# The first expert's products in high and low parts

### What does this kernel compute?

```python
xn = _layernorm(x, axis=-1)
x = x + attention(xn, Wq, Wkv_down, Wk_up, Wv_up, Wo) + experts(xn, router_w, router_b, w1, w2)
...
    kv_latent = x @ Wkv_down.T
    k = (kv_latent @ Wk_up.T).reshape(b, t, N_HEADS, HEAD_DIM)
    v = (kv_latent @ Wv_up.T).reshape(b, t, N_HEADS, HEAD_DIM)
...
    h = jax.nn.gelu(jnp.einsum('btd,edf->ebtf', x, w1), approximate=False)
    y = jnp.einsum('ebtf,efd->ebtd', h, w2)
    out = jnp.einsum('bte,ebtd->btd', gates[..., :E], y) + gates[..., E:] * x
```

### What does the change do?

Expert 0 uses `split3` for the same products as the others. ScalarE writes the high parts of its w1 (between the table load and q_hi), of its gelus, and of its w2; Pool writes x's high and low parts, the low parts of w1 and w2 of expert 0 and of three of its gelu chunks. VectorE's four instructions on x's parts are gone. On TensorE the latent products stand ahead of `up(0)` instead of behind it.

```diff
@@ -56,7 +56,7 @@
 
 def split_of(e, c):
 
-    return SPLIT.get(c) if e else None
+    return SPLIT.get(c)
 
 
 def lows_upto(e, c):
@@ -294,11 +294,11 @@
                 return nc.gpsimd.tensor_tensor(out, whole, high.bitcast(fp32), ALU.subtract)
 
             def split_w1(e):
-                pool.wait_ge(w1_hi_set, e)
+                pool.wait_ge(w1_hi_set, e + 1)
                 low(w1_lo[:, e % 2, :], w_f[:, e, 0:F], w1_hi[:, e % 2, :]).then_inc(w1_split, 1)
 
             def split_w2(e):
-                pool.wait_ge(w2_hi_set, e)
+                pool.wait_ge(w2_hi_set, e + 1)
                 low(w2_lo[:, e % 2, :], w_f[:, e, F:F + NSPLIT * 128], w2_hi[:, e % 2, :]).then_inc(w2_split, 1)
 
             def add_gated(e):
@@ -309,11 +309,17 @@
                     pool.wait_ge(res_in, 16)
                 nc.gpsimd.tensor_tensor(acc[:, :], acc[:, :], yg[:, e % 2, :], ALU.add).then_inc(yg_added, 1)
 
+            for piece in range(2):
+                pool.wait_ge(xf_set, piece + 1)
+                cols = X_PIECES[piece][0]
+                nc.gpsimd.tensor_copy(xhi[:, cols], xf[:, cols]).then_inc(xhi_set, 1)
+                pool.wait_ge(xhi_set, piece + 1)
+                low(xlo[:, cols], xf[:, cols], xhi[:, cols]).then_inc(xlo_set, 1)
+            split_w1(0)
             for e in range(E):
                 if e + 1 < E:
                     split_w1(e + 1)
-                if e:
-                    split_w2(e)
+                split_w2(e)
                 for c in range(FC):
                     if split_of(e, c) == "pool":
                         pool.wait_ge(gelu_done, FC * e + c + 1)
@@ -355,6 +361,8 @@
                 nc.scalar.copy(w1_hi[:, e % 2, :], w_f[:, e, 0:F]).then_inc(w1_hi_set, 1)
 
             def high_w2(e):
+                if e == 0:
+                    act.wait_ge(w2_first, 16)
                 if e >= 3:
                     act.wait_ge(down_done, e - 1)
                 nc.scalar.copy(w2_hi[:, e % 2, :], w_f[:, e, F:F + NSPLIT * 128]).then_inc(w2_hi_set, 1)
@@ -403,7 +411,7 @@
                 nc.scalar.activation(hf[:, e % 2, c, :], src, ACT.Gelu).then_inc(gelu_done, 1)
                 if c == 0 and e + 1 < E:
                     high_w1(e + 1)
-                if c == 1 and e:
+                if c == 1:
                     high_w2(e)
 
             whole_x(2)
@@ -411,6 +419,7 @@
             nc.scalar.copy(downT[:, :, :], psum[:, DOWN_T_BANK, 0:R].unsqueeze(1).to_broadcast([128, 2, R])).then_inc(
                 downT_set, 1)
             nc.scalar.preload_act_table_set("gelu_and_others")
+            high_w1(0)
             unit("q")
             for j in range(2):
                 act.wait_ge(latent_ready, j + 1)
@@ -491,16 +500,6 @@
 
             def low(out, whole, high):
                 return nc.vector.tensor_tensor(out, whole, high.bitcast(fp32), ALU.subtract)
-
-            def high_x(piece):
-                dve.wait_ge(xf_set, piece + 1)
-                cols = X_PIECES[piece][0]
-                nc.vector.tensor_copy(xhi[:, cols], xf[:, cols]).then_inc(xhi_set, 1)
-
-            def low_x(piece):
-                dve.wait_ge(xhi_set, piece + 1)
-                cols = X_PIECES[piece][0]
-                low(xlo[:, cols], xf[:, cols], xhi[:, cols]).then_inc(xlo_set, 1)
 
             moments(0)
             moments(1)
@@ -602,10 +601,6 @@
             route("second")
             unit("q")
             unit("gates")
-            high_x(0)
-            high_x(1)
-            low_x(0)
-            low_x(1)
             unit("k", 0)
             unit("k", 1)
             for s in range(3, S + FC):
@@ -687,29 +682,20 @@
 
             def up(s):
                 e, c = divmod(s, FC)
-                if s == 0:
-                    pe.wait_ge(w_in[0], 16)
-                elif c == 0:
-                    pe.wait_ge(w1_split, e)
-                    if e == 1:
+                if c == 0:
+                    pe.wait_ge(w1_split, e + 1)
+                    if e == 0:
                         pe.wait_ge(xlo_set, 2)
                 if s >= 2:
                     pe.wait_ge(gelu_done, s - 1)
                 w = slice(128 * c, 128 * c + 128)
-                if e == 0:
-                    nc.tensor.matmul(psum[:, UP[s % 2], :], w_f[:, 0, w], xf[:, 0:W], start=True,
-                                     stop=True).then_inc(up_done, 1)
-                    return
                 split3(psum[:, UP[s % 2], :], w1_hi[:, e % 2, w], w1_lo[:, e % 2, w], xhi[:, 0:W],
                        xlo[:, 0:W]).then_inc(up_done, 1)
 
             def down(s):
                 e, c = divmod(s, FC)
                 if c == 0:
-                    if e == 0:
-                        pe.wait_ge(w2_first, 16)
-                    else:
-                        pe.wait_ge(w2_split, e)
+                    pe.wait_ge(w2_split, e + 1)
                     if e == 1:
                         pe.wait_ge(gatesT_set, 1)
                     elif e == 5:
@@ -811,8 +797,8 @@
             turn_x(2)
             pe.wait_ge(kvw_in, 32)
             nc.tensor.transpose(psum[:, DOWN_T_BANK, 0:R], kvw[0:R, 0:D], ident[0:R, 0:R]).then_inc(downT_ready, 1)
+            unit("latent")
             up(0)
-            unit("latent")
             up(1)
             unit("gates")
             unit("k")
```

### Where does the old version spend its time?

One profiled execution on the slowest core, in us unless ns is written; L12 is line 12 of the kernel. 1 busy time (PEld: TensorE's weight loads), 2 busy tenths in 40 slices (PEclk: granted clock), 3 DMA queues, 4 the chain that ended last, 5 costly groups with the idle time before them and its releaser, 6 DMA issues.

```text
span 117.5 us, 1610 instructions; the slowest of 8 cores (116.4 to 117.5 us)
## 1 busy us (share of the span) xinstructions
PE 112.2 (95%) x555; PEld 61.0 (52%) x555; DVE 88.8 (76%) x100; ACT 81.4 (69%) x128; POOL 56.0 (48%) x52
## 2 busy tenths in 40 slices
PE   6998999999999999999999999989999999999990
PEld 6863334554675757666566565653343433243350
DVE  0646886247977987888878788837999999989941
ACT  4337997593764847648466576379989989899440
POOL 2000042429599899999999999992000000000000
PEclk9999999999999999999999999999999999999999
DMA  3796045059999899963798000000000000000002
GB/s 78 119 218 257 0 138 150 35 166 276 323 416 283 244 250 227 269 173 89 168 218 200 29 0 3 0 0 11 0 0 0 0 0 0 6 0 0 0 0 89
DMA packets 5832, 13.03 MB, mean 111 GB/s; under 512 B 1340, under 2 KB 2304, under 8 KB 5824
## 3 DMA queue, kind: packets, MB, share of 16 engines
q1 hardware_dynamic: 5536, 12.66, 39.2%
q10 hardware_dynamic: 288, 0.26, 0.6%
HBM read 7.87 MB, written 0.28 MB: 69 GB/s over the span
## 4 chain that ended last, share of the span: by engine, by line
PE 84%; DMA 5%; DVE 5%; ACT 3%; SPq 1%; issue 1%
PE psum L804 15%; PE psum L841 13%; PE psum L215 11%; PE psum L217 9%; PE psum L216 9%; PE psum L726 8%; PE psum L782 6%; DMA x<-x_dram 5%; PE psum L700 3%; PE psum L855 2%; DVE halfmax L566 2%; PE psum L864 2%; PE psum L767 2%; PE psum L756 2%; PE psum L745 1%; DVE k_lo L493 1%
## 5 line engine op out<-in xcount | busy, mean ns | idle before, releaser
L566 DVE TENSOR_REDUCE halfmax<-psum 128x4 f32<-128x2048 f32 x16 | 36.7, 2293 | 9.8 <-PE psum L782 9.7
L454 ACT ACTIVATE P<-psum 128x1024 f32<-128x1024 f32 x32 | 30.7, 1029 | 4.0 <-PE psum L804 3.7
L294 POOL TENSOR_TENSOR w_lo<-w_f,w_hi 128x512 fp32r<-128x512 f32 (+1 forms) x14 | 16.7, 1208 | 23.1 <-ACT w_hi L355 19.8
L294 POOL TENSOR_TENSOR h_lo<-hf,h_hi 128x512 fp32r<-128x512 f32 x21 | 26.4, 1293 | 0.0
L635 DVE TENSOR_TENSOR sums<-sums,P 128x2048 f32<-128x2048 f32 (+1 forms) x12 | 25.3, 2114 | 1.3 <-ACT P L454 0.3
L403 ACT ACTIVATE hf<-psum 128x512 f32<-128x512 f32 x32 | 19.2, 601 | 6.1 <-PE psum L217 5.4
L402 ACT ACTIVATE h_hi<-psum 128x512 fp32r<-128x512 f32 x21 | 12.6, 602 | 11.9 <-PE psum L217 11.9
L804 PE MATMUL psum<-qst,kst 97*128 97x512 f32 x64 | 19.5, 424 | 0.2 <-ACT P L454 0.2
L804 PEld LDWEIGHTS psum<-qst,kst 97*128 97x128 f32 x64 | 10.8, 188 | 13.4 <-ACT P L454 9.8
L841 PE MATMUL psum<-P,v 128*32 128x512 f32 x128 | 16.8, 603 | 0.0
L215 PE MATMUL psum<-xhi,w_lo 128*128 128x512 f32 x28 | 14.4, 514 | 0.0
(11 more groups left out here) (95 smaller groups left out, 120.5 us busy)
## 6 DMA issues: line engine op xcount, KB each, us to landing
w_f<-w_dram SPq DMA_DIRECT2D x7, 512.0 KB, 7.1
kst<-k_hi SPq DMA_DIRECT2D x16, 128.0 KB, 2.7
gbc<-gates_d SPq DMA_DIRECT2D x2, 768.0 KB, 11.8
qst<-q_hi SPq DMA_DIRECT2D x16, 64.0 KB, 3.4
kst<-k_lo SPq DMA_DIRECT2D x8, 128.0 KB, 2.7
w_f<-w_dram SPq DMA_DIRECT2D x2, 256.0 KB, 6.3
gbc<-gates_d SPq DMA_DIRECT2D x1, 512.0 KB, 9.6
qst<-q_lo SPq DMA_DIRECT2D x8, 64.0 KB, 3.2
```

The costliest lines, as they stand in the source:

```text
L294: return nc.gpsimd.tensor_tensor(out, whole, high.bitcast(fp32), ALU.subtract)
L454: nc.scalar.activation(P[i % PB][:, 2 * pair:2 * pair + 2, :], psum[:, bank:bank + 2, :], ACT.Exp, scale=SCALE).then_inc(drained, 1)
L566: nc.vector.reduce_max(halfmax[:, g, kh, :, qt], psum[:, AUX:AUX + HG, :], AX.X).then_inc(aux_read, 1)
```

### How fast was the old version?

| | before |
|---|---|
| median of 3 runs | 120.05 us (119.31 to 120.11) |
| profiled execution | 119.38 us, span 117.5 us |
| spans of the 8 cores | 116.4 to 117.5 us |
| TensorE (PE) busy | 112.2 us, 95% of the span |
| VectorE (DVE) busy | 88.8 us, 76% |
| ScalarE (ACT) busy | 81.4 us, 69% |
| GpSimd (POOL) busy | 56.0 us, 48% |
| chain that ended last | PE 84%, DMA 5%, DVE 5%, ACT 3% |
| TensorE's fp32 up products of expert 0 (L700), 10 to 50 us | 8 records for 4 products, mean 618 ns |
| ScalarE's h_hi (L402), 10 to 50 us | 12, mean 603 ns |
| ScalarE's high part of w2 (L360), 10 to 50 us | 4, mean 521 ns |
| VectorE's xhi and xlo, 16.17 us on | 0.48 and 0.74 us |
| granted TensorE clock | 1.0 in every 10 us stretch up to 80 us |

### What was expected?

The prediction took the product for v to wait on a chain through ScalarE, ending in VectorE's second k_lo. Its terms, 1.8 + 0.5 - 0.3 = 2.0 us of delay, led to 122.0 us, range 120.9 to 123.3.

### Faster or slower?

The kernel now needs 1.7% more time.

The changed kernel took 122.1 us (median of 5 runs, 121.27 to 122.28) beside 119.62 us of the kernel before (5 runs); the ratio is 1.0173, 95% interval 1.0144 to 1.0201. The profiled execution of after took 121.27 us.

The account below looks back on a forecast made before the run.

Parts of the forecast that it names:

- ScalarE's added passes: Ahead of the second k_hi: five new passes, 3.0 us, of which 1.8 us on the chain after gap and overlaps.
- The wait of the first gelu for Pool and TensorE: First gelu starts at 16.1 to 16.8 us, 0.4 to 1.1 us after ScalarE is free; 0.5 in the sum.
- Two down products behind v: Last two of expert 0's seven shorter products, the only ones that count; they save 0.3 us.
- The other five shorter products: Four up and one down product ahead of v, 0.15 us shorter each, in the shadow of the wait, so not counted.
- the delay is passed on to the end: Behind v TensorE and Pool are nearly full, so the 2.0 us delay reaches the end.
- the rival in which the waits on the row maxima absorb it: Between 26 and 35 us waits absorb the delay, shorter products stay: 119.3 us; no separate chance given.
- the chain ahead of v: Around 13 to 23 us TensorE works behind a ScalarE chain; v starts when the second k_lo ends at 21.2 us.
- The predicted sum of 2.0 us: Added passes 1.8, plus first gelu's wait 0.5, less shorter down products 0.3 us.

Follow-up runs that it names:

- with fillers: Three small matmuls of ones, result unused, added ahead of the latent to the changed kernel with w1's high part by Pool; ratio 1.0203 to the kernel before.

### Why was the prediction right, and where it was not?

The prediction was 122.0 us, slower, and the kernel took 122.1. The main cause is the one it named: splitting the first expert puts five ScalarE passes and one Pool pass ahead of the second k_hi, on which the product for v and all behind it wait. From ScalarE's table load, just ahead of the changed stretch, v starts 2.22 us later and the last addition into the output 1.94 us later; on cores at full clock the span grew from 117.1 to 119.0 us. With the moves (x's parts on Pool, the latent ahead of the first up product) and expert 0's up products alone split, v came 1.56 us later than before, the last addition 1.63; with the moves and its down products alone split, 1.10 and 0.84. With the moves alone, 0.55 and 0.59. So on a core at full clock it is the split work and not the moves that makes most of the 2 us, and at the end it is the split up products more than the down products: 1.04 us beyond the moves, against 0.25.

Point by point:

- ScalarE's added passes were put at 1.8 us on the chain. High w1 took 0.63. From the start of the first gelu's work to v it was 21.24 - 15.22 = 6.02 us before and 23.34 - 16.25 = 7.09 after, 1.07 more: three h_hi (0.60, 0.50 and 0.49) and w2's 0.40, less the gap of 0.67 that was filled and about 0.2 by which two older passes shortened, as they now follow another closely. Together 1.7. A pass of 0.60 us took 0.49 to 0.50 of the chain behind another. The Trainium skill, page ScalarE: Activation LUTs, section What ACT_TABLE_LOAD costs, states an overlap of about 93 ns for back-to-back activations; these rows agree, with 0.10 to 0.11 us.
- The wait of the first gelu for Pool and TensorE was put at 0.4 to 1.1 us, 0.5 in the sum. Measured: 0.51. Pool's low part took 1.26 us and not the 2.02 that its first one took before.
- Two down products behind v were to give back 0.3 us. Measured: 2.22 - 1.94 = 0.28; with the down products alone split 1.10 - 0.84 = 0.26, and with them left in fp32 nothing (1.56 at v, 1.63 at the end). The other five shorter products gave nothing in the whole change, since TensorE waited 0.45 us for k_lo ahead of v all the same.
- That the delay is passed on to the end held, and the rival in which the waits on the row maxima absorb it did not happen.

Where it went wrong: it let the chain ahead of v run through ScalarE only, and took the moved latent for free. In the kernel before, the chain is on TensorE from 10.35 us until the third gelu starts, at 18.43. With the moves alone, TensorE idles 0.73 us ahead of the latent, where the first up product had stood, and then has both up products in front of k; the third gelu waits 0.89 us for it, and v comes 0.55 us later. In the whole change this is hidden, since ScalarE is later still; the two paths are within a microsecond of one another, which is why taking off either half of the split recovers 0.7 to 1.1 us at v, and not more. Without the four ScalarE passes of the down products, the larger part of the predicted 1.8 us, the last addition came only 1.94 - 1.63 = 0.31 us sooner, as the shorter down products go with them.

What it did not have at all is the clock. In four of the five runs of the changed kernel one to two cores had a mean granted clock of 0.986, and spans of 119.7 to 120.5 us, where the cores at full clock had a median of 119.0: 7 of 40 cores, beside 9 of 160 before. The run that was profiled had no such core, so its trace shows only the chain. With the moves alone 9 of 72 cores were lowered, so the lower clock already comes with the moves. Two of them are in a trace: after the 0.73 us wait the latent took 3.60 and 3.29 us instead of 1.95, and v started 1.70 us later than on cores at full clock. With three small matmuls in the idle place ahead of the latent of the whole change, none of 32 cores was lowered and the ratio went from 1.0173 to 1.0131. By the two ratios the clock is worth about 0.5 us of 120, an estimate, since their intervals overlap.

The predicted sum of 2.0 us thus describes a core at full clock. That 122.0 came within 0.1 us of the median is partly luck: the forecast started from 120.05, the median of three runs of before, and the five runs beside the change had 119.62, so the medians lie 2.48 us apart. The 0.43 us too much in the start stands where the lower clock was left out.

### What carries over to other kernels?

A cheaper instruction for the busiest engine gains only behind the last wait of its stage: ask first which engine's queue the stage waits for, and count what the cheaper form adds to that queue. Here TensorE saved 0.15 us on each of seven products, five of them ahead of a wait for ScalarE, and paid with five passes on ScalarE and a wait for Pool. When a product is moved out of a place where it filled idle time, look at the granted clock of all cores afterwards, not only at the chain of the slowest one in one profile.

### What did the hardware show that was not expected?

Short idle times of TensorE were followed by half clock, on some cores only. In a kernel in which Pool made the high part of w1 as well, TensorE of one core waited 1.56 us ahead of the latent, and its granted clock was 0.64 from 12 to 14 us, 0.51 from 14 to 16 and 1.00 from 16 on; its span was 120.3 us and that of a neighbour with the full clock 118.1, part of which is the longer wait itself. The Trainium skill, page TensorE: Matmul & The Clock Gate, section HAM oscillation — how this bites in real kernels, tells of idle time between bursts after which the next burst starts at the low clock; the trace agrees in kind, with shorter waits than in that section's example. The length of that one wait does not decide it: in the same execution a core that had waited 1.04 us there kept the full clock, and one that had waited 0.74 us had 0.50 from 12 to 14 us. Why one core falls and another doesn't was not settled.

A VectorE instruction can be held up by a Pool instruction for as long as that runs. In the changed kernel a comparison of 36 columns that took 0.20 us before took 1.09: it started at 14.16, Pool's low part of w1 at 13.93, and both ended within 0.06 us of each other.

```profile
13.93 0.19 DVE L535 TENSOR_REDUCE top<-key 128x4 f32<-128x36 f32 x1
14.16 1.09 DVE L536 TENSOR_TENSOR key<-key,top 128x36 f32<-128x36 f32 x1
15.28 0.20 DVE L546 TENSOR_TENSOR key<-key,pick 128x36 f32<-128x36 f32 x1
```

The reduction at 13.93, with one input, started beside it and was not held up. The Trainium skill, page SBUF — State Buffer, section Who interferes with whom, states that the two engines share a port pair that one instruction holds to its end, and that a VectorE instruction with two inputs in SBUF needs its read side; these rows agree. There it cost nothing, as the gates were not waited for. In the kernel in which Pool made w1's high part at about 10 us, with fillers, two normalisations of x took 2.12 us on one core and 0.60 on another, the slow pair ending 0.08 us after Pool's low part, and TensorE waited 0.95 us behind it. These instructions read one tensor and columns of scalars; why they are held up too was not settled.
